# A macaron block on one core: split weights kept and fetched in 48 pieces, and a recurrence stepped per group of four sequences

## The chip, the cores and the metric

The kernel runs on one core of a Trainium2 chip. The metric is the device time of one execution in microseconds (us), lower is better. Three runs of the kernel before were timed; one more execution was profiled, and all rows below come from that one.

## What is computed

Eight sequences of 256 tokens and 256 features go through three residual parts. `_L0_ffn_ref` is a mixture of experts (8 experts of hidden width 176, the best two of a token, plus one shared expert); it runs twice, with the same weights. Between the two runs stands a gated delta rule with 6 heads.

```python
x = x + 0.5 * _L0_ffn_ref(_layernorm(x), gate_w, w1, w2, w3, sw1, sw2, sw3)
x = x + _L0_attn_ref(_layernorm(x), ...)
x = x + 0.5 * _L0_ffn_ref(_layernorm(x), gate_w, w1, w2, w3, sw1, sw2, sw3)

def _step(S, xs):                       # the recurrence inside _L0_attn_ref
    qt, kt, vt, gt, bt = xs
    S = S * jnp.exp(gt)[..., None, None]
    pred = jnp.einsum('bhk,bhkv->bhv', kt, S)
    delta = (vt - pred) * bt[..., None]
    S = S + jnp.einsum('bhk,bhv->bhkv', kt, delta)
    return (S, jnp.einsum('bhk,bhkv->bhv', qt, S))
```

## The kernel before

Every engine has its own instruction list, and the lists are tied together by counting semaphores. The matrix products are made of three passes each: a value is split into a high and a low part, and `acc3` (lines 378 to 380) adds low by high, high by low and high by high.

**Feed-forward, both runs.** A run has NJ = 62 jobs of 128 rows: 46 tiles of rows sorted by expert ("ex") and 16 tiles for the shared expert ("sh"). In run 0 the order is 12 "sh", 46 "ex", 4 "sh"; in run 1 it is 6, 46, 10. A job goes: turn the rows (line 611), up products, `silu` on ScalarE (1009), product on VectorE (1560), turn (648), down products, and for "ex" `result` (1033), which ScalarE copies to `ysb`. SyncE loads the sorted rows (`xin`, line 451, 128 KB) and stores the result (line 457, 128 KB), one of each per job; `load(i)` is queued behind `store(i - 7)`, and TensorE turns the rows two jobs before it multiplies them. GpSimd scatters rows before a run (1282) and gathers results from line 1295. The SBUF of the split weights (w13h, w13l: 128 partitions x 9 experts x 352 columns, two tiles each; w2h, w2l: 88 partitions x 9 x 256, two each) is reused by the attention, so in run 0 `keep` copies these 8 tiles to DRAM. It is called by ScalarE at the end of jobs 20, 23, ..., 41 (jobs counted from 0), one whole tile each. VectorE waits for all copies after its last combine of run 0.

**Attention chunks.** After the projections, the recurrence is taken in NC = 8 chunks of 32 steps. The sequences form NG = 2 groups of four (four sequences on the 128 partitions). The loop of TensorE per chunk c issues, in this order: `predict` (line 809, 96 products of 32x32 by 64 columns), `within` of chunk c-1 (815, 96), `turn` (825), `turn_scores`, `deltas` (837, 96), `across` of group 0 (844, 48), a wait for `dlt`, `update` (849, 96), `turn_rows` (867), `project_out` of chunk c-2 (36 products of `acc3`), `across` of group 1 (48) and `scores`. The chain from chunk to chunk is: `predict`, then on VectorE `tmpR` (1793) and `R` (1795), then `deltas`, then `dlt` on ScalarE (1173), then `update`, then on VectorE `S` (1824), and `predict` of the next chunk. Each of these steps handles both groups at once, and each semaphore (`r_ok`, `R_ok`, `d_ok`, `dlt_ok`, `su_ok`, `S_ok`) counts one per chunk.

**Bringing the weights back.** `bring_back` on SyncE waits for progress of the chunk loop and then fetches whole tiles, as soon as the attention is done with the SBUF below: w13h0 (line 423), w13l1 (425), the four tiles of w2 (429), w13h1 and w13l0 (433). Run 1 begins with a wait for all of them.

Of the kernel before, what the change touches and what calls it, by code (L numbers as in the profile page):

```python
# [15 lines left out]
P = 128  # L16
# [58 lines left out]
LATE = 3  # L75
LN2 = 3
# [58 lines left out]
def macaron(nc, x, wq, wk, wv, wg, wa, wb, wo, cwq, cwk, cwv, a_log, dt_bias, nw, gate_w,  # L135
# [187 lines left out]
    UPS = [-(-(i + 1) * W13B // (4 * NG * FEAT)) for i in range(3)] + [-(-W13B // (4 * NG * VD))]  # L323
    DOWNS = -(-W2B // (4 * NG * H * CH))
# [74 lines left out]
    def _(sp):  # L399
# [19 lines left out]
        def bring_back():  # L419
            t = ffn[1]  # L420
            ups = [("w13h", 0), ("w13h", 1), ("w13l", 0)]
            sp.wait_ge(s["ot_ok"], NG * UPS[0])
            sp.dma_start(t["w13h"][0][:, :, :].bitcast(F32), kept["w13h"][0]).then_inc(s["back13"], 16)
            sp.wait_ge(s["on_ok"], UPS[3])
            sp.dma_start(t["w13l"][1][:, :, :].bitcast(F32), kept["w13l"][1]).then_inc(s["back13"], 16)
            sp.wait_ge(s["o_ok"], DOWNS)
            for name in ("w2h", "w2l"):
                for k in range(2):
                    sp.dma_start(t[name][k][:, :, :].bitcast(F32), kept[name][k]).then_inc(s["back2"], 16)
            for i in (1, 2):  # L430
                name, k = ups[i]
                sp.wait_ge(s["ot_ok"], NG * UPS[i])
                sp.dma_start(t[name][k][:, :, :].bitcast(F32), kept[name][k]).then_inc(s["back13"], 16)
# [109 lines left out]
    def _(pe):  # L543
# [49 lines left out]
        def feed_forward(f):  # L593
# [21 lines left out]
            def up(q):  # L615
                kind, i = JOBS[f][q]
                if q == 0 and f == 0:
                    pe.wait_ge(s["wlo_sh"], 1)
                if q == 0 and f == 1:
                    pe.wait_ge(s["back13"], 16 * 4)  # L620
# [31 lines left out]
            def down(q):  # L652
# [3 lines left out]
                if q == 0 and f == 1:  # L656
                    pe.wait_ge(s["back2"], 16 * 4)
                    pe.wait_ge(s["wo_ev"], NT)
# [131 lines left out]
        def chunk_steps():  # L790
# [39 lines left out]
            def deltas(c):  # L830
                pe.wait_ge(s["R_ok"], c + 1)
# [4 lines left out]
                for g, h, r, v in each():  # L836
                    mm = pe.matmul(ps[r, 2 + g, v], tt[r, (c * NG + g) * H + h, :], R[r, g, v],  # L837
                                   start=True, stop=True)
# [8 lines left out]
            def update(c):  # L847
                for g, h, r, v in each():
# [12 lines left out]
            def turn_rows(c):  # L861
                pe.wait_ge(s["l2_xn"], NG * (c + 1))
                if c + LN2 >= NC:
                    pe.wait_ge(s["dlt_ok"], NC)
# [22 lines left out]
            for c in range(NC + LN2 + 1):  # L887
                if 0 < c < NC:
                    predict(c)
# [43 lines left out]
    def _(act):  # L933
# [61 lines left out]
        def keep(name, k):  # L995

            act.wait_ge(s["wlo_sh"], 2)
            act.wait_ge(s["wlo_p"], PAIRS - LATE + 1)
            act.wait_ge(s["wlo_v"], LATE + 1)
            act.dma_start(kept[name][k], ffn[0][name][k][:, :, :].bitcast(F32)).then_inc(s["kept_ok"], 16)  # L1000

        def feed_forward(f):
# [35 lines left out]
            for q in range(NJ + 2):  # L1038
# [12 lines left out]
                for i, (name, k) in enumerate(itertools.product(("w13h", "w13l", "w2h", "w2l"), range(2))):  # L1051
                    if f == 0 and q == FIRST[0][0] + 8 + 3 * i:
                        keep(name, k)
# [99 lines left out]
        def chunk_steps():  # L1153
            flat = "p n h -> p (n h)"

            def outputs(c):
                act.wait_ge(s["o_ok"], c + 1)
                act.wait_ge(s["R_ok"], c + 1)
# [253 lines left out]
    def _(v):  # L1412
# [140 lines left out]
        def feed_forward(f):  # L1553
# [79 lines left out]
            if f == 0:  # L1633
                v.wait_ge(s["kept_ok"], 16 * 8)
# [145 lines left out]
        def chunk_steps():  # L1780
# [4 lines left out]
            def residues(c):  # L1785

                vb = qkv[:, c * NG:(c + 1) * NG, 2 * QK:FEAT]
                if c == 0:
                    v.tensor_copy(R[:, :, :], vb).then_inc(s["R_ok"], 1)  # L1789
                    return  # L1790
                v.wait_ge(s["r_ok"], c)
                bg = small["bG"][:, c * NG:(c + 1) * NG, :].unsqueeze(3).broadcast_to((P, NG, H, DV))
                link(v.tensor_tensor(tmpR[:, :, :].rearrange(heads, h=H),
                                     ps[:, 0:2, 0:VD].rearrange(heads, h=H), bg, ALU.mult))
                v.tensor_tensor(R[:, :, :], vb, tmpR[:, :, :], ALU.subtract).then_inc(s["R_ok"], 1)
                if c < NC - 1:
# [12 lines left out]
            def mean_square(c):  # L1809
# [4 lines left out]
                v.wait_ge(s["R_ok"], min(c + 2, NC))  # L1814
# [4 lines left out]
            def state(c):  # L1819
                v.wait_ge(s["su_ok"], c + 1)  # L1820
                if c == 0:
                    v.tensor_copy(S[:, 1, :, :], ps[:, 0:2, 0:VD]).then_inc(s["S_ok"], 1)
                else:
                    v.tensor_tensor(S[:, (c + 1) % 2, :, :], tmpS[:, :, :], ps[:, 0:2, 0:VD], ALU.add).then_inc(s["S_ok"], 1)
# [125 lines left out]
```

## Time and profile before

| | |
|---|---|
| median of 3 runs | 760.14 us (757.71 to 769.13) |
| the profiled execution, its own time | 756.58 us |
| its span, first to last instruction | 754.8 us |
| TensorE busy, share of the span | 68% |
| VectorE, ScalarE, GpSimd busy | 63%, 38%, 33% |
| mean granted TensorE clock | 0.831 |

The span is what the engines' instructions cover; the remaining 1.8 us of the profiled execution lie around it. A busy share is an average over very different stages, so what a change is worth has to be read from the stage that it touches. In the rows below, the last bracket of a timeline row is the engine's idle time just before that instruction and what ended it; "issue" there means that the profile shows nothing that the engine waited for. In rows of engines, PEld is the weight load of TensorE, ACT is ScalarE, DVE VectorE, POOL GpSimd, SP SyncE, and a q behind a name means its queue of instructions.

### The profile page before, as it was taken

To read this page: it belongs to the slowest core of one execution; us is meant where nothing else is said; L and a number is where in the kernel's file an instruction comes from. 1 tells how busy PE (TensorE), PEld (TensorE's weight loads), DVE (VectorE), ACT (ScalarE), POOL (GpSimd) and SP (SyncE) were. 2 spreads that over 40 slices of the span, in tenths; PEclk is the share of its full clock that TensorE was granted. 3 is DMA by queue.
4 is the path that set the end of the run, shared out by engine and by line. 5 is a ranking of instruction groups with operands and counts; after the bars stand their busy time and mean duration, and the time that the engine had idled before them with its cause. 6 is when DMAs were issued, how large, how long until landed. Compare 5 with 4: busy or idle time off the path is not lost.

```text
span 754.8 us, 18518 instructions
## 1 busy us (share of the span) xinstructions
PE 511.6 (68%) x7054; PEld 461.6 (61%) x7054; DVE 474.6 (63%) x984; ACT 288.7 (38%) x716; POOL 248.3 (33%) x231
## 2 busy tenths in 40 slices
PE   2778988679922899574200077877575779999993
PEld 1268977579911798443200066766465569999992
DVE  5888533237656468899799336858367375446665
ACT  4552544335504588930100021223152425555540
POOL 1558500044073100299199900000003543005135
PEclk9879989879965799878755569989895689999996
DMA  9983577476230000002500550023822324437435
GB/s 232 316 317 123 169 257 264 135 205 188 94 90 21 1 1 2 0 2 38 132 0 0 124 46 5 4 89 110 186 87 93 105 67 163 124 118 210 134 91 161
DMA packets 76312, 85.01 MB, mean 113 GB/s; under 512 B 33748, under 2 KB 68996, under 8 KB 74244
## 3 DMA queue, kind: packets, MB, share of 16 engines
q1 hardware_dynamic: 66536, 54.76, 25.8%
q0 software_dynamic: 6144, 16.79, 6.9%
q10 hardware_dynamic: 3548, 12.28, 5.2%
q8 instruction: 60, 0.98, 0.6%
q14 instruction: 24, 0.20, 0.1%
HBM read 42.35 MB, written 41.45 MB: 111 GB/s over the span
## 4 chain that ended last, share of the span: by engine, by line
PE 48%; DVE 18%; POOL 10%; DMA 10%; issue 9%; ACT 4%; SPq 1%; DVEq 0%; POOLq 0%; ACTq 0%
PE ps L378 11%; PE ps L379 10%; PE ps L380 10%; DMA xin<-sorted_x 6%; POOL yg L1295 3%; PE ps L648 3%; PE ps L611 3%; POOL U L1380 3%; POOL tmpP L1374 3%; PE ps L849 2%; PE ps L837 2%; DVE ysum L1641 2%; PE ps L809 2%; DMA yg<-sorted_y,posi 1%; PE ps L815 1%
## 5 line engine op out<-in xcount | busy, mean ns | idle before, releaser
L1282 POOL DMA_INDIRECT sorted_x<-xn,posi x64 | 67.1, 1049 | 181.6 <-DVE posi L1541 163.0
L1295 POOL DMA_INDIRECT yg<-sorted_y,posi x64 | 61.7, 964 | 195.3 <-DMA sorted_y<-ysb 156.9
L1560 DVE TENSOR_TENSOR a<-sil,ps 128x176 f32<-128x176 f32 x124 | 41.7, 336 | 116.5 <-ACT sil L1009 115.2
L378 PE MATMUL ps<-w2h,al 88*128 (+1 forms) x248 | 83.7, 338 | 0.8 <-DVE al L1573 0.8
L1009 ACT ACTIVATE sil<-ps 128x176 f32<-128x176 f32 x124 | 39.4, 318 | 109.6 <-PE ps L380 109.5
L378 PE MATMUL ps<-w13h,xl 128*128 (+1 forms) x216 | 73.6, 341 | 8.2 <-issue 7.6
L380 PE MATMUL ps<-w13h,xh 128*128 (+1 forms) x216 | 72.7, 337 | 0.0
L379 PE MATMUL ps<-w13l,xh 128*128 (+1 forms) x216 | 72.6, 336 | 0.0
L379 PE MATMUL ps<-w2l,ah 88*128 (+1 forms) x248 | 72.4, 292 | 0.0
L380 PE MATMUL ps<-w2h,ah 88*128 (+1 forms) x248 | 72.0, 290 | 0.0
L837 PE MATMUL ps<-R,tt 32*32 32x64 f32 x768 | 15.0, 228 | 73.4 <-DVE R L1789 69.0
L837 PEld LDWEIGHTS ps<-R,tt 32*32 32x32 f32 x768 | 13.1, 113 | 75.0 <-issue 75.0
L648 PE MATMUL ps<-ident,a 128*88 128x128 f32 x248 | 50.5, 287 | 10.7 <-DVE a L1560 10.7
L1566 DVE TENSOR_TENSOR xl<-ps,xh 128x256 fp32r<-128x256 f32 x108 | 45.8, 424 | 16.7 <-ACT xh L1017 15.6
L1573 DVE TENSOR_TENSOR al<-ps,ah 88x256 fp32r<-88x256 f32 x124 | 51.1, 412 | 1.2 <-ACT ah L1024 0.8
L378 PEld LDWEIGHTS ps<-w2h,al 88*128 88x128 f32 x248 | 49.9, 201 | 3.1 <-DVE al L1573 2.8
L1024 ACT CAST ah<-ps 88x256 fp32r<-88x256 f32 x124 | 46.1, 372 | 12.5 <-PE ps L648 12.0
L379 PEld LDWEIGHTS ps<-w2l,ah 88*128 88x128 f32 x248 | 50.0, 202 | 0.0
L380 PEld LDWEIGHTS ps<-w2h,ah 88*128 88x128 f32 x248 | 49.5, 200 | 0.0
L378 PEld LDWEIGHTS ps<-w13h,xl 128*128 128x128 f32 x216 | 43.1, 200 | 9.3 <-issue 9.2
L1033 ACT COPY ysb<-ps 128x256 f32<-128x256 f32 x92 | 34.3, 373 | 30.6 <-PE ps L380 30.3
L611 PE MATMUL ps<-ident,xin 128*128 128x128 f32 x184 | 37.2, 285 | 12.9 <-DMA xin<-sorted_x 12.9
(232 smaller groups left out, 1382.4 us busy)
## 6 DMA issues: line engine op xcount, KB each, us to landing
xin<-sorted_x SPq DMA_DIRECT2D x92, 128.0 KB
sorted_y<-ysb SPq DMA_DIRECT2D x92, 128.0 KB
sorted_x<-zero SPq DMA_DIRECT2D x8, 736.0 KB, 14.2
kept_w13h<-w13h ACTq DMA_DIRECT2D x2, 1584.0 KB
kept_w13l<-w13l ACTq DMA_DIRECT2D x2, 1584.0 KB
w13h<-kept_w13h SPq DMA_DIRECT2D x2, 1584.0 KB, 17.1
w13l<-kept_w13l SPq DMA_DIRECT2D x2, 1584.0 KB, 6.8
r<-in_L_ffn_w_dram SPq DMA_DIRECT2D x16, 176.0 KB, 5.5
```

The source lines that it names most:

```text
L378: pe.matmul(dst, ll, rh, start=start, stop=False, **kw)
L379: pe.matmul(dst, lh, rl, start=False, stop=False, **kw)
L380: return pe.matmul(dst, lh, rh, start=False, stop=stop, **kw)
L611: mm = pe.transpose(ps[:, 2 + x_ % 2, k * P:(k + 1) * P], rows[:, k * P:(k + 1) * P], ident[:, C_ID:C_ID + P])
L648: mm = pe.transpose(ps[0:HH, 4 + q % 2, k * P:(k + 1) * P], t["a"][:, q % 2, k * HH:(k + 1) * HH], ident[:, C_ID:C_ID + P])
L837: mm = pe.matmul(ps[r, 2 + g, v], tt[r, (c * NG + g) * H + h, :], R[r, g, v], start=True, stop=True)
L1024: act.copy(t["ah"][:, q % 2, :, :], ps[0:HH, 4 + q % 2, 0:D].rearrange("p (k t) -> p k t", k=2)).then_inc(s["ah_ok"], 1)
L1282: pool.indirect_dma_start(sorted_x[g][:, :], bass.IndirectOffsetOnAxis(ap=ffn[f]["posi"][:, g, n * TOP + k:n * TOP + k + 1], axis=0), rows ...
L1295: pool.indirect_dma_start(t["yg"][:, slot % GR, :], None, sorted_y[g][:, :], bass.IndirectOffsetOnAxis(ap=ffn[f]["posi"][:, g, n * TOP + k ...
L1560: v.tensor_tensor(t["a"][:, q % 2, :], t["sil"][:, q % 2, :], ps[:, q % 2, HID:UP], ALU.mult).then_inc(s["a_ok"], 1)
L1566: v.tensor_tensor(t["xl"][:, x_ % XS, :, :], ps[:, 2 + x_ % 2, 0:D].rearrange("p (k t) -> p k t", k=KD), t["xh"][:, x_ % XS, :, :].bitcast ...
L1573: v.tensor_tensor(t["al"][:, q % 2, :, :], ps[0:HH, 4 + q % 2, 0:D].rearrange("p (k t) -> p k t", k=2), t["ah"][:, q % 2, :, :].bitcast(F3 ...
```

## The change

It has two parts. First, each of the 8 copies out and 8 copies back becomes several: the w13 tiles go by expert (36 pieces of 128 rows of 1,408 bytes, 176 KB), the w2 tiles by three experts (12 pieces of 88 rows of 3,072 bytes, 264 KB). `keep(i)` is called by ScalarE at the end of each job 14 to 61, one piece per job. `bring_back` walks through the 8 chunks and fetches at each the pieces whose place the attention has left. Second, the six links of the chunk chain are issued per group, and their semaphores count two per chunk. `within` and `update` now hold their own waits for `dlt_ok`; the wait that stood between `across` and `update` is gone. In `bring_back`, the waits on `d_ok` and `su_ok` are written with c + 2, while these semaphores now count two per chunk.

```diff
+KEPT = 4 * NE + 4 * 3
         def bring_back():
-            t = ffn[1]
             ups = [("w13h", 0), ("w13h", 1), ("w13l", 0)]
-            sp.wait_ge(s["ot_ok"], NG * UPS[0])
-            sp.dma_start(t["w13h"][0][:, :, :].bitcast(F32), kept["w13h"][0]).then_inc(s["back13"], 16)
...
+            downs = [("w2h", 0), ("w2h", 1), ("w2l", 0), ("w2l", 1)]
+            def fetch_up(name, k, e):
+                sp.dma_start(ffn[1][name][k][:, e, :].bitcast(F32), kept[name][k][:, e, :]).then_inc(s["back13"], 16)
+            def fetch_down(name, k, c):
+                es = slice(c // 2 * 3, c // 2 * 3 + 3)
+                sp.dma_start(ffn[1][name][k][:, es, :].bitcast(F32), kept[name][k][:, es, :]).then_inc(s["back2"], 16)
+            for c in range(NC):
+                sp.wait_ge(s["o_ok"], c + 1)
+                if c in (1, 3, 5):
+                    fetch_down(*downs[0], c)
+                    fetch_down(*downs[1], c)
+                if c > 0:
+                    sp.wait_ge(s["ot_ok"], NG * c)
+                    mine = [i for i in range(3 * NE) if ((i + 1) * UP - 1) // (NG * FEAT) == c - 1]
+                    for i in mine[:2]:
+                        fetch_up(*ups[i // NE], i % NE)
+                    sp.wait_ge(s["d_ok"], min(c + 2, NC))
+                    for i in mine[2:3]:
+                        fetch_up(*ups[i // NE], i % NE)
+                    sp.wait_ge(s["su_ok"], min(c + 2, NC - 1))
+                    for i in mine[3:]:
+                        fetch_up(*ups[i // NE], i % NE)
+                if c in (1, 3, 5):
+                    fetch_down(*downs[2], c)
+                    fetch_down(*downs[3], c)
+                sp.wait_ge(s["on_ok"], c + 1)
+                for e in range(NE):
+                    if ((e + 1) * UP - 1) // (NG * VD) == c:
+                        fetch_up("w13l", 1, e)
...
-            def predict(c):
-                pe.wait_ge(s["S_ok"], c)
-                for g, h, r, v in each():
+            def predict(c, g):
+                pe.wait_ge(s["S_ok"], NG * (c - 1) + g + 1)
+                for g, h, r, v in each([g]):
...
             def within(c):
+                pe.wait_ge(s["dlt_ok"], NG * (c + 1))
...
-                    deltas(c)
+                    deltas(c, 0)
+                    deltas(c, 1)
                     if c > 0:
                         across(c, 0)
-                    pe.wait_ge(s["dlt_ok"], c + 1)
                 if c < NC - 1:
-                    update(c)
+                    update(c, 0)
+                    update(c, 1)
...
-        def keep(name, k):
-            act.wait_ge(s["wlo_sh"], 2)
-            act.wait_ge(s["wlo_p"], PAIRS - LATE + 1)
-            act.wait_ge(s["wlo_v"], LATE + 1)
-            act.dma_start(kept[name][k], ffn[0][name][k][:, :, :].bitcast(F32)).then_inc(s["kept_ok"], 16)
+        def keep(i):
+            if i == 0:
+                ... (the same three waits)
+            name, k = (("w13h", "w13l") if i < 4 * NE else ("w2h", "w2l"))[i % 4 // 2], i % 2
+            es = slice(i // 4, i // 4 + 1) if i < 4 * NE else slice((i - 4 * NE) // 4 * 3, (i - 4 * NE) // 4 * 3 + 3)
+            act.dma_start(kept[name][k][:, es, :], ffn[0][name][k][:, es, :].bitcast(F32)).then_inc(s["kept_ok"], 16)
...
-                    if f == 0 and q == FIRST[0][0] + 8 + 3 * i:
-                        keep(name, k)
+                if f == 0 and 0 <= q - FIRST[0][0] - 2 < KEPT:
+                    keep(q - FIRST[0][0] - 2)
...
-                act.wait_ge(s["d_ok"], c + 1)
-                act.copy(dlt[:, :, :], ps[:, 2:4, 0:VD]).then_inc(s["dlt_ok"], 1)
+                for g in range(NG):
+                    act.wait_ge(s["d_ok"], NG * c + g + 1)
+                    act.copy(dlt[:, g, :], ps[:, 2 + g, 0:VD]).then_inc(s["dlt_ok"], 1)
...
             def residues(c):
-                v.wait_ge(s["r_ok"], c)
...
+                for g in range(NG):
...
+                    v.wait_ge(s["r_ok"], NG * (c - 1) + g + 1)
+                    link(v.tensor_tensor(tmpR[:, g, :]..., ps[:, g, 0:VD]..., small["bG"][:, n, :]..., ALU.mult))
+                    v.tensor_tensor(R[:, g, :], vb, tmpR[:, g, :], ALU.subtract).then_inc(s["R_ok"], 1)
...
             def state(c):
-                    v.tensor_tensor(S[:, (c + 1) % 2, :, :], tmpS[:, :, :], ps[:, 0:2, 0:VD], ALU.add).then_inc(s["S_ok"], 1)
+                for g in range(NG):
+                    v.wait_ge(s["su_ok"], NG * c + g + 1)
+                        v.tensor_tensor(S[:, (c + 1) % 2, g, :], tmpS[:, g, :], ps[:, g, 0:VD],
+                                        ALU.add).then_inc(s["S_ok"], 1)
```

## Rows read from the trace of the kernel before

**Rows 1.** The page: the chain that ended last, share of the span by engine.

```profile
PE 48%; DVE 18%; POOL 10%; DMA 10%; issue 9%; ACT 4%; SPq 1%; DVEq 0%; POOLq 0%; ACTq 0%
```

**Rows 2.** Windows of run 0: stretch, length, busy time of the engines, granted clock, DMA share, GB/s.

```profile
75.60:96.80 21.20, 21.20 (x163) 20.98 (x161) 10.91 (x32) 11.58 (x38) 9.43 (x10) 1.00 0.57 197
98.90:175.80 76.90, 58.30 (x354) 55.63 (x355) 25.90 (x71) 28.96 (x88) 9.61 (x10) 0.82 0.64 205
175.80:188.00 12.20, 12.20 (x95) 12.09 (x94) 9.22 (x27) 7.40 (x24) 5.72 (x6) 1.00 0.59 178
188.00:198.00 10.00, 10.00 (x78) 9.89 (x78) 7.91 (x23) 5.79 (x19) 0.00 (x0) 1.00 0.40 126
```

**Rows 3.** Timeline of TensorE in run 0: two stalls of the stretch; the register loads in run 1.

```profile
102.09 0.69 PE L611 MATMUL ps<-ident,xin 128*128 128x128 f32 x2 [3.21 <-DMA xin<-sorted_x]
...
138.53 0.66 PE L378 MATMUL ps<-w13h,xl 128*128 x1 [5.72 <-issue]
...
667.81 0.42 PE L378 MATMUL ps<-w13h,xl 128*128 x1 [1.16 <-issue]
```

**Rows 4.** The chain in order of time, one of seven long xin loads in run 0.

```profile
94.49 7.56 DMA xin<-sorted_x
```

**Rows 5.** Windows of the chunk loop, columns as in rows 2; the last five are chunks 3 to 7.

```profile
434.00:444.00 10.00, 6.29 (x204) 5.60 (x208) 1.04 (x2) 0.80 (x1) 0.23 (x1) 0.50 1.00 83
470.80:486.30 15.50, 12.39 (x530) 10.83 (x518) 12.48 (x26) 4.31 (x10) 0.00 (x0) 1.00 0.02 5
486.30:506.30 20.00, 14.73 (x518) 13.04 (x516) 12.44 (x27) 4.67 (x11) 0.00 (x0) 0.83 0.24 84
506.30:521.40 15.10, 12.63 (x518) 11.10 (x516) 10.72 (x21) 4.57 (x11) 0.00 (x0) 1.00 0.08 17
521.40:547.50 26.10, 14.81 (x518) 12.95 (x516) 12.62 (x28) 4.67 (x11) 0.00 (x0) 0.87 0.81 207
547.50:560.80 13.30, 10.75 (x422) 9.42 (x420) 9.31 (x18) 4.57 (x11) 0.00 (x0) 1.00 0.21 77
```

**Rows 6.** Timeline of ScalarE and SyncE: a copy out, the silu behind it, a load's issue.

```profile
130.81 0.55 ACTq L1000 DMA_DIRECT2D kept_w2h<-w2h  x1
131.70 0.32 ACT L1009 ACTIVATE sil<-ps 128x176 f32<-128x176 f32 x1 [0.59 <-PE ps L380]
...
134.69 2.00 SPq L451 DMA_DIRECT2D xin<-sorted_x  x1
```

**Rows 7.** Timeline, TensorE in the chunk loop: four of 18 idle times (issue); one fetch.

```profile
440.93 1.70 PE L849 MATMUL ps<-dlt,qkv 32*32 32x64 f32 x52 [1.52 <-issue]
...
459.85 0.36 PE L815 MATMUL ps<-dlt,dec 32*32 32x64 f32 x11 [1.74 <-issue]
...
490.81 0.34 SPq L423 DMA_DIRECT2D w13h<-kept_w13h  x1
...
498.71 1.60 PE L849 MATMUL ps<-dlt,qkv 32*32 32x64 f32 x50 [4.03 <-issue]
...
537.05 2.55 PE L849 MATMUL ps<-dlt,qkv 32*32 32x64 f32 x83 [6.17 <-issue]
```

**Rows 8.** Timeline of TensorE: waits on the chain itself, in chunks 0, 1 and 6.

```profile
437.92 1.49 PE L849 MATMUL ps<-dlt,qkv 32*32 32x64 f32 x44 [0.90 <-ACT dlt L1173]
...
443.69 2.78 PE L809 MATMUL ps<-S,kT 32*32 32x64 f32 x96 [1.06 <-DVE S L1822]
...
526.24 0.64 PE L837 MATMUL ps<-R,tt 32*32 32x64 f32 x29 [0.53 <-DVE sc L1868]
```

**Rows 9.** Groups by line: half and full width (busy us, mean ns).

```profile
L1805 DVE TENSOR_TENSOR ol<-ps,oh 128x384 fp32r<-128x384 f32 x16 | 8.1, 550 | 1.9 <-ACT oh L1168 1.8
...
L1793 DVE TENSOR_TENSOR tmpR<-ps,sm_bG 128x768 f32<-128x768 f32 x7 | 6.7, 957 | 10.1 <-PE ps L809 10.1
L1173 ACT COPY dlt<-ps 128x768 f32<-128x768 f32 x8 | 6.4, 799 | 82.4 <-PE ps L837 82.4
```

**Rows 10.** Timeline of TensorE: the first up product of run 1.

```profile
596.73 0.63 PE L378 MATMUL ps<-w13h,xl 128*128 128x352 f32 x1 [0.59 <-DVE xl L1566]
```

More of the change, by code:

```diff
@@ L322, in macaron @@
     t1 = weights(1, [Q0, Q0 + W13B, Q0 + 2 * W13B, G0], [BR + i * SL for i in range(4)])
-    UPS = [-(-(i + 1) * W13B // (4 * NG * FEAT)) for i in range(3)] + [-(-W13B // (4 * NG * VD))]
-    DOWNS = -(-W2B // (4 * NG * H * CH))
     xn2 = at("xn2", 16 * KB, [P, NT, D])
@@ L419, in bring_back @@
         def bring_back():
-            t = ffn[1]
             ups = [("w13h", 0), ("w13h", 1), ("w13l", 0)]
-            sp.wait_ge(s["ot_ok"], NG * UPS[0])
-            sp.dma_start(t["w13h"][0][:, :, :].bitcast(F32), kept["w13h"][0]).then_inc(s["back13"], 16)
[L424 to L429, printed above, removed]
@@ L619, in up @@
                 if q == 0 and f == 1:
-                    pe.wait_ge(s["back13"], 16 * 4)
+                    pe.wait_ge(s["back13"], 16 * 4 * NE)
                     pe.wait_ge(s["posi_ok"], NG + 1)
@@ L656, in down @@
                 if q == 0 and f == 1:
-                    pe.wait_ge(s["back2"], 16 * 4)
+                    pe.wait_ge(s["back2"], 16 * 4 * 3)
                     pe.wait_ge(s["wo_ev"], NT)
@@ L828, in turn, with deltas @@
                     mm.then_inc(s["ot_ok"], 1)
-            def deltas(c):
-                pe.wait_ge(s["R_ok"], c + 1)
+            def deltas(c, g):
+                pe.wait_ge(s["R_ok"], NG * c + g + 1)
                 if c > LN2:
@@ L835, in deltas @@
                     pe.wait_ge(s["inv_r"], 16 * NQ)
-                for g, h, r, v in each():
+                for g, h, r, v in each([g]):
                     mm = pe.matmul(ps[r, 2 + g, v], tt[r, (c * NG + g) * H + h, :], R[r, g, v],
@@ L845, in across, with update @@
                               start=(h == 0), stop=False, skip_group_check=True)
-            def update(c):
-                for g, h, r, v in each():
+            def update(c, g):
+                pe.wait_ge(s["dlt_ok"], NG * c + g + 1)
+                for g, h, r, v in each([g]):
                     mm = pe.matmul(ps[r, g, v], qkv[r, c * NG + g, QK + h * DK:QK + (h + 1) * DK],
@@ L863, in turn_rows @@
                 if c + LN2 >= NC:
-                    pe.wait_ge(s["dlt_ok"], NC)
+                    pe.wait_ge(s["dlt_ok"], NG * NC)
                 for g in range(NG):
@@ L888, in chunk_steps @@
                 if 0 < c < NC:
-                    predict(c)
+                    predict(c, 0)
+                    predict(c, 1)
                 if 0 < c <= NC:
@@ L1050, in feed_forward @@
                     high_down(q - 2)
-                for i, (name, k) in enumerate(itertools.product(("w13h", "w13l", "w2h", "w2l"), range(2))):
-                    if f == 0 and q == FIRST[0][0] + 8 + 3 * i:
-                        keep(name, k)
+                if f == 0 and 0 <= q - FIRST[0][0] - 2 < KEPT:
+                    keep(q - FIRST[0][0] - 2)
         def store_results():
@@ L1157, in outputs @@
                 act.wait_ge(s["o_ok"], c + 1)
-                act.wait_ge(s["R_ok"], c + 1)
+                act.wait_ge(s["R_ok"], NG * (c + 1))
                 for g in range(NG):
@@ L1633, in feed_forward @@
             if f == 0:
-                v.wait_ge(s["kept_ok"], 16 * 8)
+                v.wait_ge(s["kept_ok"], 16 * KEPT)
                 v.sem_inc(s["moe_ok"], 1)
@@ L1785, in residues @@
             def residues(c):
[L1787 to L1790, printed above, removed]
-                v.wait_ge(s["r_ok"], c)
[L1792 to L1796, printed above, removed]
+                for g in range(NG):
+                    n = c * NG + g
+                    vb = qkv[:, n, 2 * QK:FEAT]
+                    if c == 0:
+                        v.tensor_copy(R[:, g, :], vb).then_inc(s["R_ok"], 1)
+                        continue
+                    v.wait_ge(s["r_ok"], NG * (c - 1) + g + 1)
+                    link(v.tensor_tensor(tmpR[:, g, :].rearrange("p (h d) -> p h d", h=H),
+                                         ps[:, g, 0:VD].rearrange("p (h d) -> p h d", h=H),
+                                         small["bG"][:, n, :].unsqueeze(2).broadcast_to((P, H, DV)), ALU.mult))
+                    v.tensor_tensor(R[:, g, :], vb, tmpR[:, g, :], ALU.subtract).then_inc(s["R_ok"], 1)
+                if 0 < c < NC - 1:
                     gt = ge[:, 2, :].rearrange("p (n h) -> p n h", h=H)[:, c * NG:(c + 1) * NG, :].unsqueeze(3).broadcast_to(
@@ L1819, in state @@
             def state(c):
[L1820 to L1823, printed above, removed]
-                    v.tensor_tensor(S[:, (c + 1) % 2, :, :], tmpS[:, :, :], ps[:, 0:2, 0:VD], ALU.add).then_inc(s["S_ok"], 1)
+                for g in range(NG):
+                    v.wait_ge(s["su_ok"], NG * c + g + 1)
+                    if c == 0:
+                        v.tensor_copy(S[:, 1, g, :], ps[:, g, 0:VD]).then_inc(s["S_ok"], 1)
+                    else:
+                        v.tensor_tensor(S[:, (c + 1) % 2, g, :], tmpS[:, g, :], ps[:, g, 0:VD],
+                                        ALU.add).then_inc(s["S_ok"], 1)
             def normalize(c):
```

9 lines of the change are left out of this document (4 added, 5 removed).

## The prediction

> **What bounds the kernel now.** I read first the chain of work that ended last, by engine [rows 1]: TensorE holds 48% of it, but 10% is time in which a DMA was awaited and 9% is "issue", time in which TensorE waited for nothing that the profile shows. These two are the shares that a change of transfers could reach. To see where they lie I cut run 0 and the chunk loop into windows.
>
> Run 0 [rows 2]: a job of the expert part has 16 matrix products (6 up, 6 down, 2 and 2 turns). From 75.6 to 96.8 us ten jobs took 21.2 us, 2.12 each, and TensorE never stopped at a granted clock of 1.00 (2.4 GHz). Between 98.9 and 175.8 lie 22 jobs (354 products) in 76.9 us, at a mean clock of 0.82, so part of it at the lower level (1.2 GHz). From 188 on the pace is clean again. By the code the whole-tile copies leave at the ends of jobs 20 to 41, which is this stretch. Inside it TensorE stands still for xin (3.21 us before 102.09) and, at the job that loads registers with the expert numbers, 5.72 us for "issue"; the same loads in run 1, where no copy flies, cost 1.16 [rows 3]. The chain shows seven xin loads of 5.5 to 8.5 us; the first is issued at 94.49, just after the first copy, and takes 7.56 [rows 4].
>
> In the chunk loop the same thing happens to whatever feeds TensorE its instructions. Chunks 3 and 5, with 5 and 17 GB/s of traffic, take 15.5 and 15.1 us. Chunk 4, into which the first tile's fetch falls, takes 20.0, and chunk 6, with five tiles in flight at 207 GB/s, 26.1 [rows 5].
>
> **Copies out in pieces.** What goes: 22 jobs at 2.12 would be 46.6 us, so the stretch has 76.9 - 46.6 = 30.3 us too many [rows 2]. About 1.4 of that belong to the register loads and stay (the 1.16 us of run 1 and its wake) [rows 3]. Of the other 28.9 the question is how much stays because 9.5 MB still have to go out, now in 48 jobs. In a tile copy a DMA engine moves rows of 12,672 bytes, in a piece rows of 1,408 or 3,072; a load of xin has rows of 1,024. If xin waits for one foreign row per own row, as 7.56 us with whole tiles suggests, the wait shrinks by four to nine times, well inside the lead of some 4.4 us that a load has (issued at 94.49, it was missed from 98.9 on) [rows 3, 4]. As for room: a w13 piece per job is 180,224 bytes in 2.12 us, 85 GB/s. Xin and stores alone fill 0.40 of the DMA engines at 126 GB/s (188 to 198), so 85 GB/s more are about 0.27; beside gathers (175.8 to 188, clean pace) the sum is 0.59 + 0.27 = 0.86 [rows 2]. The eight gathers that GpSimd sends at once at the start are the tightest 10 us. I leave 2 us for them (0 to 10): saving 27 us, bounds 19 to 30.
>
> What it adds: 40 more issues on ScalarE. One copy's issue takes 0.55 us at 130.81 (the other seven 0.29 to 0.35). Queued behind it is the next job's silu, which starts at 131.70 and still idled 0.59 before, waiting for TensorE [rows 6]. So 0.89 us are free in each job and the issue costs nothing. If that cover went (issues can take long: SyncE's at 134.69 took 2.00 with tiles in flight), each job would lose the rest; that is a rival below. VectorE's wait for all copies comes after the combines near 230 us, the last piece goes out at job 61: no cost.
>
> The Trainium skill speaks against the pieces: its page "DMA: Bandwidth & Descriptors" (section "Bandwidth") wants transfers of 1 MiB or more for three quarters of the peak. By it 176 KB a piece wastes engine time, and the sum would be that of the third rival. The trace does not agree here: 128 KB loads and stores, two a job, run at clean pace with 0.40 of the engines.
>
> **Bringing back in pieces.** What goes: against the mean of chunks 3 and 5, 15.3 us, chunk 4 has 4.7 and chunk 6 has 10.8 us too many, 15.5 together; clocks of 0.83 and 0.87 instead of 1.00 are part of it [rows 5]. The core of it is one idle time each, 4.03 us before 498.71, after a tile's fetch was issued at 490.81, and 6.17 before 537.05; idle times of that kind are there without traffic too, 1.74 before 459.85 [rows 7]. What comes: all 9.5 MB now move inside the loop (before, 1.6 MB came after it), and spread over chunks 2 to 8 of the loop. Because `d_ok` and `su_ok` now count two per chunk, waits for c + 2 are long met when SyncE reaches them: the four or five w13 pieces of a chunk leave together, with four w2 pieces in three of the chunks. Nothing waits behind `bring_back` on SyncE but run 1's sorted rows, needed later. The extra cost per fetch under small rows has no row of its own. From below, zero or a little less: from 434 to 444 us the loads of `tt`, runs of 128 bytes, filled the DMA engines to 1.00, and the idle time in there was 1.52 us, less than the quiet 1.74 [rows 5, 7]. From above, pieces hurt like tiles: 15.5 us for the 7.0 MB that moved in chunks 4 and 6 (84 GB/s by 20.0 us, 207 by 26.1) is 2.2 us per MB, and 9.5 MB give 21, so 5.5 lost instead of 15.5 won [rows 5]. Scaled by row length (1,408 and 3,072 to 12,672), 6.3 MB and 3.2 MB give 1.6 + 1.7, about 3 us; I take that, as the 434 row is nearer to it than the tiles: saving 12.5, bounds -5.5 to 15.5.
>
> The Trainium skill's page "Runtime: NRT & Kernel Launch" (section "Instruction fetch mechanics") has instructions streamed in blocks whose change is mostly hidden. By it these idle times would not be fetches, and the second rival holds; that 4.03 and 6.17 us fall behind fetched tiles speaks against it.
>
> **The chain per group.** It can only win where TensorE waits for the chain: 0.90 us for `dlt` and 1.06 for `S` in chunk 0; after that `within` and `turn` cover `tmpR` and `R`, and `project_out`, `across` and `scores` cover `S`. What remains per chunk is a wait of about 0.2 for `dlt` (four times) and, in chunks 4 to 7, 0.36 to 0.53 for `sc`, which stands behind `R` and `tmpS` on VectorE, and 0.3 for `xlo` twice (the two of chunk 0 and one of the four of `sc` stand in [rows 8]). Sum 1.96 + 0.9 + 1.75 + 0.6 = 5.2 us at most. The price: 384 columns take 0.55 us where 768 take 0.957, so 0.14 per pair, 21 pairs, 3.0 us; on ScalarE, by the same ratio, 2 x 0.46 - 0.80 = 0.12, eight times, 1.0 [rows 9]. All on the path that would be 4.0 us lost; but the first half starts half a `predict` (0.77 us) earlier, so most is hidden. `update` of group 1 is queued behind its own `dlt` wait, with 48 products of group 0 ahead of it as cover. I take 3.5 us saved, bounds -4.0 to 5.2.
>
> **The end of the attention and run 1** stay: run 1 starts at 596.73 on VectorE's `xl` and not on a fetch [rows 10], and the last piece is now one of 176 KB, due some 30 us earlier.
>
> Sum: 756.6 - 27 - 12.5 - 3.5 = 713.6 us for a profiled execution. The median of the runs stood 3.6 above it; the stalls that go are what varies with traffic, so I add 1.4: **715 us**, own range 705 (756.6 less 30, 15.5 and 5.2) to 724.
>
> **Rivals.** *The idle times of the loop stay*: TensorE's "issue" time depends on bytes or on something else than row length; with pieces in every chunk it is then paid in each. 713.6 + 12.5 = 726, and with the upper bound 732. For it: 1.74 us occur with no traffic at all. *Xin still comes late around the gathers*: 10 us stay in run 0, 722 to 726. For it: the 0.86 above, before the eight gathers. *The pieces do not do what they are for*: total bytes decide, both stalls stay; 713.6 + 27 + 18 = 759, no change. Against it: 197 GB/s of short rows at clean pace from 75.6 to 96.8 [rows 2]. *Slower*: issues on ScalarE become as long as SyncE's 2.00 us, since both engines now issue in the same job; 2.00 - 0.89 = 1.1 us by 46 jobs is 51 us, which eats the gain (765); from about 2.3 us per issue it is 65 us and 778, over 2% slower. Against it: eight issues of 0.29 to 0.55 among the largest transfers.
>
> **How the numbers follow.** Forecast 0.62, idle times stay 0.20, late xin 0.10, no effect 0.05, slower 0.03. Runs of this kernel differ by more than 1%, so about 2% (745 us) is what a measurement can tell. The first three are faster by more than that: 0.92; within 0.05; slower 0.03. The range for 8 in 10 goes from 704 to the upper end of the second case, 734.
>
> **What the changed profile would show.** Right: the expert jobs at 2.12 us throughout, with a clock near 1.00, no xin in the chain for over 4 us, ScalarE's issues under 0.6; chunks 4 and 6 at 15 to 16 us with no idle time over 2 us; `S` and `dlt` absent from TensorE's waits in chunk 0. Wrong: idle times of 3 us or more now in every chunk, or silu waiting behind an issue. My number fails most easily by the size of the remaining fetch cost.

## The result and the profile after

The changed kernel takes **731.58 us** (median of 4 runs, 727.84 to 735.09); the kernel before, run beside it, 760.83 (4 runs, 757.71 to 769.13). The ratio is 0.963, 95% interval 0.956 to 0.970: faster by some 29 us, where 45 were forecast. The time lies inside the range, and at the time of the second rival (726, upper bound 732). The profiled execution took 732.49 us. Ratios here and below compare undisturbed runs, so they need not equal the quotient of two medians.

The two profiled executions differ by 24 us. Cut at the same pieces of work (the 24th, 46th and 62nd `silu`, called jobs 24, 46 and 62 from here on, the first `deltas`, the first and the seventh `predict`), the difference is: up to job 24 +3.4, jobs 24 to 46 -26.8, jobs 46 to 62 +2.4, from there to the first `deltas` +1.6, chunk 0 -2.8, the six chunks from the first to the seventh `predict` -0.8, the rest of the attention and run 1 +0.1, the end -1.3. One term of the sum arrived whole, one hardly at all. The +3.4 up to job 24 is no effect of the change: all profiled executions of this study, whatever the kernel, reach job 24 at either 97.5 to 99.5 or 102.0 to 103.6 us (before 98.9, after 102.4; the full change with other counts in e1 97.5, and e3, whose run 0 is that of the kernel before, 102.3). The traces show what parts them. In six of the seven late ones TensorE waits 1.9 to 3.3 us for the first sorted rows near 70 us, before any copy leaves, and the granted clock from 69 to 75 us is 0.65 to 0.75; in the early ones that wait is absent and the clock is 1.00. The seventh, e11, misses later loads.

The chain that ended last, after, share of the span by engine (answers to [rows 1]):

```profile
PE 51%; DVE 13%; POOL 11%; DMA 9%; issue 8%; SPq 5%; ACT 3%; POOLq 0%; DVEq 0%; ACTq 0%
```

DMA and "issue", the two shares that the change aimed at, fell only from 10% and 9% to 9% and 8% of a shorter span.

**Run 0**, windows of jobs 24 to 46 and of jobs 46 to 62, columns as in [rows 2]:

```profile
102.30:152.40 50.10, 47.40 (x355) 46.15 (x353) 24.57 (x71) 27.33 (x88) 9.61 (x10) 1.00 0.71 219
152.40:187.60 35.20, 33.57 (x249) 32.15 (x247) 22.91 (x64) 18.39 (x58) 5.73 (x6) 1.00 0.75 227
```

The same 22 jobs as in the second window of [rows 2] now take 50.1 us instead of 76.9, at a clock of 1.00 instead of 0.82, with slightly more traffic (219 GB/s instead of 205). The stalls inside them, timeline of TensorE (answers to [rows 3]):

```profile
126.42 0.42 PE L377 MATMUL ps<-w13h,xl 128*128 x1 [1.79 <-issue]
...
143.30 0.44 PE L631 MATMUL ps<-ident,xin 128*128 128x128 f32 x2 [0.78 <-DMA xin<-sorted_x]
...
169.06 0.44 PE L631 MATMUL ps<-ident,xin 128*128 128x128 f32 x2 [1.29 <-DMA xin<-sorted_x]
```

The register loads cost 1.79 (5.72 before), and xin is missed by about one microsecond instead of three. But it is still missed, also behind job 46 beside the eight gathers, where nothing was missed before: the chain in order of time has these loads, the last row being two of them (answers to [rows 4]):

```profile
138.13 5.13 DMA xin<-sorted_x
145.50 4.48 DMA xin<-sorted_x
160.83 10.65 DMA xin<-sorted_x x2
```

The 35.2 us of jobs 46 to 62 are one execution's: the ten kernels with these copies out (after, e1, e2 and e4 to e10) take 33.2 to 40.2 there, against 32.8 before and 33.9 in e3.

One of ScalarE's issues and the silu behind it (answers to [rows 6]):

```profile
141.61 0.33 ACTq L1027 DMA_DIRECT2D kept_w13l<-w13l  x1
142.56 0.32 ACT L1036 ACTIVATE sil<-ps 128x176 f32<-128x176 f32 x1 [0.59 <-PE ps L379]
```

The silu still idles 0.59 us for TensorE: the issue is hidden. All 48 issues take 0.29 to 0.55 us.

**The chunk loop**, windows from `predict` to `predict`, chunks 1 to 6 (answers to [rows 5]), and their sum:

```profile
421.50:435.10 13.60, 8.23 (x488) 7.58 (x484) 8.17 (x14) 3.31 (x6) 0.00 (x0) 0.94 0.03 6
435.10:454.50 19.40, 13.77 (x520) 12.64 (x516) 10.74 (x19) 2.80 (x7) 0.00 (x0) 0.82 0.48 127
454.50:470.50 16.00, 12.15 (x532) 10.81 (x521) 11.93 (x26) 4.47 (x11) 0.00 (x0) 1.00 0.21 61
470.50:490.20 19.70, 15.18 (x521) 13.58 (x519) 12.79 (x31) 4.83 (x12) 0.00 (x0) 0.83 0.47 138
490.20:505.30 15.10, 12.27 (x517) 10.95 (x516) 11.13 (x23) 4.82 (x12) 0.00 (x0) 1.00 0.21 58
505.30:524.70 19.40, 14.92 (x518) 13.42 (x518) 12.81 (x30) 4.83 (x12) 0.00 (x0) 0.82 0.37 102
sum 103.20, PE 76.52 PEld 68.99 DVE 67.57 ACT 25.05 POOL 0.00; mean PE 12.75 PEld 11.50 DVE 11.26 ACT 4.18 POOL 0.00
```

The one long chunk of 26 us is gone, but every second chunk now takes 19.4 to 19.7 us at a clock of 0.82 to 0.83: those in which w2 pieces move too. TensorE's idle time in them, and SyncE's issues of two of them (answers to [rows 7]):

```profile
447.45 2.34 PE L871 MATMUL ps<-dlt,qkv 32*32 32x64 f32 x75 [3.73 <-issue]
...
465.14 1.19 PE L871 MATMUL ps<-dlt,qkv 32*32 32x64 f32 x68 [1.74 <-issue]
...
481.98 2.23 PE L871 MATMUL ps<-dlt,qkv 32*32 32x64 f32 x73 [3.17 <-issue]
...
499.75 1.32 PE L871 MATMUL ps<-dlt,qkv 32*32 32x64 f32 x79 [2.39 <-issue]
...
516.56 2.56 PE L871 MATMUL ps<-dlt,qkv 32*32 32x64 f32 x85 [3.49 <-issue]
```

```profile
440.73 1.76 SPq L425 DMA_DIRECT2D w13h<-kept_w13h  x4
442.54 0.78 SPq L429 DMA_DIRECT2D w2l<-kept_w2l  x2
...
474.51 1.18 SPq L429 DMA_DIRECT2D w2h<-kept_w2h  x2
476.04 2.49 SPq L425 DMA_DIRECT2D w13h<-kept_w13h  x5
```

All these pieces leave within three to five microseconds behind `turn`, and the idle time in the next `update` begins about 4 us after the first of them. 75 products in 2.34 us are 31 ns each behind the 3.73 us; 79 in 1.32 are 17 ns each behind 2.39: after the long stop TensorE runs at the lower of its two levels (granted clock 0.50 from 447.5 to 449.7, 1.00 from 499.8 to 501.0). The place is fixed in the program: 75, 68, 73, 79 and 85 products of `update` come behind it in every kernel below with the split chain, and from one idle place of this kind to the next lie 128 products, each with its weight load, or a multiple of that (127 and 255 at times). The page's DMA queues have a kind that fits it:

```profile
q8 instruction: 60, 0.98, 0.6%
```

60 packets of 0.98 MB are 16.3 KB each. So I read these idle times as TensorE waiting for its next block of instructions. The times of q8's packets in the traces bear this out: in all 13 profiled executions, each of the 213 "issue" idle times between the first `deltas` and the seventh `predict` ends 1.2 to 1.7 us after such a packet has landed. They also show what the pieces do. The stop before 447.45 ends 1.40 us after its packet, which took 1.10 us but started only at 444.95, 3.24 us after the stop before it had ended (441.71); in the loops without traffic (e8 and e10 below) it comes 1.0 to 1.7 us after a stop. Queues in the trace after, 441.75 to 444.94, then 444.94 to 447.40 (packets, MB, share of the 16 engines' time; q1 is SyncE's):

```profile
q1 hardware_dynamic: 447, 0.78, 94.8%
```

```profile
q1 hardware_dynamic: 365, 0.59, 78.0%
q8 instruction: 1, 0.02, 2.8%
```

So the block comes late because its transfer starts late, while the pieces fill the DMA engines. Which engine carries it, and what it waits for there, the traces do not show.

### The profile page after: what moved, and what is told of

It reads as the page before. It is cut to its first block, busy times and chain, and to the rows that moved or that the text cites. A ratio compares the mean times of both kernels' runs of the same rounds, so it can differ in the third digit from the quotient of the medians.

```text
span 730.7 us, 18631 instructions
## 1 busy us (share of the span) xinstructions
PE 501.8 (69%) x7054; PEld 455.9 (62%) x7054; DVE 476.6 (65%) x1006; ACT 289.7 (40%) x724; POOL 247.0 (34%) x231
## 3 DMA queue, kind: packets, MB, share of 16 engines
q1 hardware_dynamic: 71936, 54.77, 26.8%
## 4 chain that ended last, share of the span: by engine, by line
PE 51%; DVE 13%; POOL 11%; DMA 9%; issue 8%; SPq 5%; ACT 3%; POOLq 0%; DVEq 0%; ACTq 0%
PE ps L377 11%; PE ps L378 11%; PE ps L379 11%; PE ps L631 3%; DMA xin<-sorted_x 3%; PE ps L668 3%; POOL U L1407 3%; POOL tmpP L1401 3%; DMA sorted_x<-zero 2%; POOL yg L1322 2%; PE ps L871 2%; PE ps L858 2%; DVE ysum L1668 2%; POOL sorted_x L1309 2%; SPq L406 2%
## 5 line engine op out<-in xcount | busy, mean ns | idle before, releaser
L1587 DVE TENSOR_TENSOR a<-sil,ps 128x176 f32<-128x176 f32 x124 | 41.5, 335 | 107.4 <-ACT sil L1036 107.4
L377 PE MATMUL ps<-w2h,al 88*128 (+1 forms) x248 | 82.0, 331 | 1.0 <-DVE al L1600 1.0
L377 PE MATMUL ps<-w13h,xl 128*128 (+1 forms) x216 | 72.1, 334 | 4.5 <-issue 3.9
L379 PE MATMUL ps<-w13h,xh 128*128 (+1 forms) x216 | 71.0, 329 | 0.0
L377 PEld LDWEIGHTS ps<-w2h,al 88*128 88x128 f32 x248 | 48.4, 195 | 3.0 <-DVE al L1600 2.9
L574 PE MATMUL ps<-ident,xn 128*128 128x128 f32 x64 | 14.2, 393 | 45.9 <-DVE xn L1478 45.0
L1060 ACT COPY ysb<-ps 128x256 f32<-128x256 f32 x92 | 34.3, 373 | 26.8 <-PE ps L379 26.8
## 6 DMA issues: line engine op xcount, KB each, us to landing
sorted_x<-zero SPq DMA_DIRECT2D x8, 736.0 KB, 13.8
```

The source lines that it names most:

```text
L377: pe.matmul(dst, ll, rh, start=start, stop=False, **kw)
L379: return pe.matmul(dst, lh, rh, start=False, stop=stop, **kw)
L1587: v.tensor_tensor(t["a"][:, q % 2, :], t["sil"][:, q % 2, :], ps[:, q % 2, HID:UP], ALU.mult).then_inc(s["a_ok"], 1)
```

## The experiments

The times of each stand beside runs of the kernel before on the same chip (757.0, 759.7 and 757.5 us in the three groups e1 to e4, e5 to e8, e9 to e11). "The stretch" is the time from the first to the seventh `predict` in the profiled execution: 103.9 before, 103.2 after. "To run 1" means up to its first `silu`.

### e1: the counts corrected

```
-                    sp.wait_ge(s["d_ok"], min(c + 2, NC))
+                    sp.wait_ge(s["d_ok"], NG * min(c + 2, NC))
...
-                    sp.wait_ge(s["su_ok"], min(c + 2, NC - 1))
+                    sp.wait_ge(s["su_ok"], NG * min(c + 2, NC - 1))
```

> Changed kernel, but SyncE's waits on d_ok and su_ok in bring_back are multiplied by the two groups, so that the pieces of a chunk wait for the products of that chunk. Timing theory (the pieces of a chunk leave in one burst behind the turn, and the burst falls on the instruction fetch for the dense products of update): the three slow chunks fall from 19.5 to about 16 us, the time from 731.6 to about 721. Bytes theory (idle time follows the bytes moved in the loop, whenever they move): chunks and time stay, 728 to 735.

Measured: 730.03 us (726.03 to 733.63), ratio 0.972 (0.964 to 0.981); stretch 103.0. Timeline of SyncE, then of TensorE:

```profile
433.28 1.22 SPq L429 DMA_DIRECT2D w2h<-kept_w2h  x2
434.54 9.33 SPq L425 DMA_DIRECT2D w13h<-kept_w13h  x4
```

```profile
441.18 2.34 PE L871 MATMUL ps<-dlt,qkv 32*32 32x64 f32 x75 [3.45 <-issue]
```

The waits do pace now (four w13 pieces over 9.33 us instead of 1.76), and nothing is won: two w2 and two w13 pieces still leave right behind `turn`, and the same `update` still stops for 3.45 us. Here too the block's packet starts late, 2.90 us after the stop before. The shorter time that the timing theory expected did not come.

### e2: the pieces alone, e3: the chain alone

e2 has the old chain with the transfers of the change; e3 the old transfers with

```
             def deltas(c):
+                for g in range(NG):
+                    act.wait_ge(s["d_ok"], NG * c + g + 1)
...
-                predict(c)
+                predict(c, 0)
+                predict(c, 1)
```

and the other links likewise.

> Kernel before with the transfers in pieces alone, the chain not split; the waits for c + 2 then mean what they say, since the semaphores count one per chunk. Timing theory: chunks near 15.5 us in the loop, time near 724 (721 plus some 3 for the chain). Bytes theory: near 735, the changed kernel without the gain of the chain.

> Kernel before with the chain per group alone, whole tiles as before. If the chain is worth what chunk 0 shows (2.8 us less up to the first predict), 757 to 758; if the halves also save their waits in later chunks, 755; if the extra instructions on VectorE and ScalarE eat it, 760 or more.

Measured: e2 728.5 us (724.06 to 733.46), ratio 0.969 (0.957 to 0.980), stretch 97.8, jobs 24 to 46 in 49.2. e3 757.69 (10 runs, 748.1 to 771.19), ratio 0.998 (0.992 to 1.004), jobs 24 to 46 in 79.2. e2 lies between the two theories' times. So the pieces are the whole gain, and the split chain is worth nothing that its interval could tell from 0: forecast -3.5 us, measured -1.9 (0.9975 of 757) with an interval of -6.4 to +2.6.

### e4 and e8: no piece inside the loop

Both put one wait ahead of the whole of `bring_back`: e4 for the end of the chunk outputs, e8 for the last `update`.

```
+            sp.wait_ge(s["on_ok"], NC)
             for c in range(NC):
```

```
+            sp.wait_ge(s["su_ok"], NG * (NC - 1))
             for c in range(NC):
```

> Changed kernel, but nothing is fetched before the last normalize of the loop, so the chunk loop has no traffic; run 1 has to wait for 9.5 MB. Both traffic theories: chunks 2 to 6 all at 15 to 16 us, idle times before update under 1.8 us, the stretch from the first to the seventh predict near 89 us instead of 103. If the split chain itself makes the idle times, it stays at 100 or more.

> Changed kernel, nothing is fetched before the last update of the loop; then the same order. The loop is without traffic, so 90 us instead of 103 for the stretch; the 48 us that remain until run 1 hold 9.5 MB at some 200 to 300 GB/s. If nothing there waits: 718 to 720. If the scatter of run 1 or its first loads are held up by the traffic, up to 10 us come back, 722 to 730.

Measured: e4 736.91 us (one run), stretch 90.1, but 73.4 us from the seventh `predict` to run 1 instead of 51.4, since TensorE must wait for the 9.5 MB; even without traffic chunk 2 took 16.9 us at a clock of 0.90, behind a stop of 2.08, chunks 3 to 6 14.5 to 15.0. e8 733.01 (721.26 to 736.76, 4 runs), ratio 0.965 (0.958 to 0.971), stretch 90.4, and 57.1 to run 1. The window over e8's stretch, columns as before:

```profile
417.40:507.80 90.40, 68.16 (x3060) 61.01 (x3052) 66.42 (x135) 25.17 (x60) 0.00 (x0) 0.99 0.04 11
```

This gives the price of the pieces in the loop: 103.2 - 90.4 = 12.8 us, from two executions on either side (103.0 in e1, 90.1 in e4). TensorE's busy time makes 76.52 - 68.16 = 8.4 of it, the same products at a lower clock (0.89 against 0.99 over the stretch), its idle time the other 4.4. The tail takes 5.7 us of the gain back in e8. The other 7 do not show in the ratio (0.965, against 0.963 after), and the median lies above what was expected: the profiled execution, 721.26 us, is the shortest of the four, and why the others are longer is open.

### e5: two thirds of the bytes, e6: short rows

e5 moves the w2 pieces behind the loop (first diff); e6 (second) sends them expert by expert (rows of 1,024 bytes instead of 3,072):

```
-                if c in (1, 3, 5):
-                    fetch_down(*downs[0], c)
-                    fetch_down(*downs[1], c)
...
+            for c in (1, 3, 5):
+                for name, k in downs:
+                    fetch_down(name, k, c)
```

```
-                es = slice(c // 2 * 3, c // 2 * 3 + 3)
...
+                for e in range(c // 2 * 3, c // 2 * 3 + 3):
...
```

> Changed kernel, but the 12 w2 pieces are fetched after the loop; the w13 pieces stay where they are. From the first to the seventh predict the changed kernel takes 103 us, the loop without traffic 90. If only the large bursts hurt (the three slow chunks are those with w2 pieces): 91 to 93 us. If every MB costs the same (5.3 of 8.3 MB stay in the loop): 98.

> Changed kernel with the w2 pieces fetched by one expert, rows of 1,024 bytes instead of 3,072, same bytes at the same places. If the row length sets the wait of a fetch, as the prediction had it, the three slow chunks lose 2 us or more each and the stretch of seven predicts falls from 103 to 97 or less. If bytes or bursts set it, it stays at 101 to 105.

Measured: e5 736.99 us, stretch 101.8; e6 730.39, stretch 100.6 (one run each). Timeline of TensorE in e5, without w2 pieces:

```profile
450.16 1.69 PE L868 MATMUL ps<-dlt,qkv 32*32 32x64 f32 x75 [2.63 <-issue]
...
485.20 2.23 PE L868 MATMUL ps<-dlt,qkv 32*32 32x64 f32 x73 [2.90 <-issue]
...
502.17 2.35 PE L868 MATMUL ps<-dlt,qkv 32*32 32x64 f32 x79 [2.39 <-issue]
```

By its windows (GB/s by length) e5 moves 5.9 MB in the stretch and the changed kernel 9.1, yet 11.4 of the 12.8 us stay: now every chunk from 2 on pays a bit instead of every second one much. Both stretches expected of e5 were missed, and e6's lies between its two. Had the cost followed the bytes, 3.2 of 9.1 MB less would have saved 4.5 us in e5, and by row length, in the prediction's own shares (1.6 for w13, 1.7 for w2), half of the 12.8 would have gone; 1.4 went. In e6 a third should have gone by row length, and 2.6 us went. Each is one execution, so neither scale fits e5, and e6 alone would not rule row length out.

### e7: the same pieces behind `update`

```
...
-                    for i in mine[:2]:
-                        fetch_up(*ups[i // NE], i % NE)
-                    sp.wait_ge(s["d_ok"], min(c + 2, NC))
-                    for i in mine[2:3]:
-                        fetch_up(*ups[i // NE], i % NE)
-                    sp.wait_ge(s["su_ok"], min(c + 2, NC - 1))
-                    for i in mine[3:]:
+                    sp.wait_ge(s["su_ok"], NG * min(c + 2, NC - 1))
+                    for i in mine:
                         fetch_up(*ups[i // NE], i % NE)
...
```

The w2 pieces follow them; only those of the second w13l tile keep their place.

> Changed kernel, all w13 and w2 pieces of a chunk wait for that chunk's update, so that none is issued between turn and update. If the moment decides (a burst ahead of the dense products), idle times before update fall under 2 us, the clock of the slow chunks returns to 1.00, the stretch falls to 92 to 95 and the time to about 721. If bytes decide, the idle times move to predict, within or deltas, the stretch stays near 103 and the time near 731.

Measured: 726.06 us (722.94 to 727.93), ratio 0.953 (0.946 to 0.959); stretch 95.4, and 51.9 from the seventh `predict` to run 1 (51.4 after). Timeline of TensorE, of SyncE, and one window:

```profile
449.05 1.30 PE L863 MATMUL ps<-dlt,qkv 32*32 32x64 f32 x75 [1.53 <-issue]
...
457.05 1.31 PE L828 MATMUL ps<-dlt,dec 32*32 32x64 f32 x77 [1.92 <-issue]
...
480.39 1.24 PE L863 MATMUL ps<-dlt,qkv 32*32 32x64 f32 x73 [1.80 <-issue]
```

```profile
450.44 2.15 SPq L425 DMA_DIRECT2D w13h<-kept_w13h  x4
452.63 0.77 SPq L429 DMA_DIRECT2D w2h<-kept_w2h  x2
```

```profile
485.90:503.60 17.70, 15.11 (x521) 13.46 (x524) 11.87 (x27) 4.92 (x12) 0.00 (x0) 0.81 0.48 139
```

The idle time at the same two products falls from 3.73 and 3.17 to 1.53 and 1.80, the products behind it run at 17 ns, and the stretch is 7.8 us shorter with the same pieces, of which 8.1 MB instead of 9.1 fall into it. e11 below, with the same `bring_back`, took 95.3. The packet of the block awaited before 449.05 started 1.19 us after the stop before (3.24 after). Part moves on: `within`, the place after it, waits up to 1.92, and one chunk still falls to a clock of 0.81. So the stretch just misses the 92 to 95 that the timing theory expected, and the time lies halfway between its 721 and the 731 of the bytes theory.

### e9 and e10: the old chain with e7's and e8's transfers

The edits are those of e7, and e8's one wait, on the kernel of e2, without the factor `NG`.

> The transfers in pieces, all pieces of a chunk behind its update as in the run before last, but the chain not split (the links of the kernel before, one semaphore count per chunk). With the split chain this took 95.4 us from the first to the seventh predict and 726 in all. If the chain per group saves what the prediction gave it outside chunk 0 (1.5 us or more): 97 us or more in the stretch, time 728 to 730. If it is worth nothing or costs something in the later chunks: 92 to 95, time 722 to 726.

> The chain not split, and nothing fetched before the last update, so the loop is without traffic: the price of the split by itself, against 90.4 us with the split chain. If the split saves waits: 92 or more. If its extra instructions cost as much as it saves: 89 to 91. If it costs: 88 or less.

Measured: e9 723.8 us (719.81 to 733.63), ratio 0.953 (0.940 to 0.966), stretch 92.3; e10 720.65 (one run), stretch 86.4:

```profile
418.30:504.70 86.40, 69.52 (x3046) 61.88 (x3046) 63.61 (x116) 24.11 (x54) 0.00 (x0) 0.98 0.05 14
```

Both came out as the last branch of their expectations had it. From the first `deltas` to the seventh `predict`, which takes in chunk 0 (8.7 us unsplit in e10, 6.5 split in e8), the split kernel takes 96.9 us (e8) and the unsplit 95.2 (e10); in the pair e7 and e9 it is 101.6 and 100.2, in e1 and e2, which also differ by the split alone, 109.9 and 105.1. (With whole tiles it is the other way, 107.4 in e3 against 113.3 before; each pair is two single executions.) Beside the pieces, then, the 2.2 us that splitting wins in chunk 0 are more than given back later. Where, TensorE's timeline shows; first e8, then e10, the same two updates:

```profile
457.20 1.19 PE L872 MATMUL ps<-dlt,qkv 32*32 32x64 f32 x68 [1.74 <-issue]
...
472.12 1.24 PE L872 MATMUL ps<-dlt,qkv 32*32 32x64 f32 x73 [1.53 <-issue]
```

```profile
453.03 0.64 PE L870 MATMUL ps<-dlt,qkv 32*32 32x64 f32 x29 [0.22 <-ACT dlt L1196]
454.63 1.19 PE L870 MATMUL ps<-dlt,qkv 32*32 32x64 f32 x67 [0.96 <-issue]
...
467.94 0.54 PE L870 MATMUL ps<-dlt,qkv 32*32 32x64 f32 x24 [0.25 <-ACT dlt L1196]
469.50 1.21 PE L870 MATMUL ps<-dlt,qkv 32*32 32x64 f32 x72 [1.01 <-issue]
```

Unsplit, TensorE waits 0.22 for `dlt` and 0.96 at the block; split, it does not wait for `dlt` and stands 1.74 at the block. From the first `deltas` to the seventh `predict`, all "issue" idle sums to 12.2 us in e10 and 22.0 in e8, the waits for other engines to 7.3 and 1.3, and TensorE's busy time to 75.6 and 73.5: the split took 6.0 us of waits away, and 9.8 us of "issue" came.

### e11: e7 with the w2 pieces sent out first

```
-            name, k = (("w13h", "w13l") if i < 4 * NE else ("w2h", "w2l"))[i % 4 // 2], i % 2
+            name, k = (("w2h", "w2l") if i < 12 else ("w13h", "w13l"))[i % 4 // 2], i % 2
...
```

so that the small pieces fall beside the eight gathers.

> Split chain, pieces behind the update, and in run 0 the 12 w2 pieces (rows of 3,072 bytes) go out first, at jobs 14 to 25, before any gather, the w13 pieces after them. In the changed kernel jobs 46 to 62 take 35.2 us where they took 32.8 before. If the long rows beside the gathers make xin late there: 33 us, time some 2 to 5 below 726. If pieces of any length beside gathers do: 35 to 40 as now, time unchanged.

Measured: 731.05 us (723.26 to 734.18), ratio 0.964 (0.954 to 0.974). Jobs 46 to 62 took 34.2 us, within the 33.2 to 40.2 that the other order gives, and xin is missed at the front, beside the larger pieces: 1.04 us before 86.04 and 1.74 before 95.45, where the others miss 0.43 at most. No gain that these runs show; that the tight place moves with the larger pieces rests on one execution.

## Why the prediction was right and wrong

The time fell inside the range by its upper end, which had been drawn for the second rival; the forecast's own range ended at 724. So the hit is that rival's, and of the forecast one term of three is right. Of the signs named beforehand, ScalarE's issues stayed under 0.6 us, and `S` and `dlt` left TensorE's waits in chunk 0. But the expert jobs took 2.28 us instead of 2.12, the chain still has xin loads of over 4 us, and chunks 4 and 6 took 19.7 and 19.4 us, with idle times of 3.17 and 3.49.

**Copies out: right in size, and the runs agree with the mechanism.** Forecast 27 us; 26.8 came in jobs 24 to 46, and 2.4 went back behind them. That xin did not wait for room stands: there is more traffic in the window than before, and the clock is 1.00. That it waited behind long foreign rows is not shown by itself, since a piece is also a ninth or a third of a tile and the pieces leave one per job; no run sent short rows in a burst, or long rows in small pieces. Nor did all loads become short: the usual one took 2.5 us in jobs 24 to 46 (median of 11 whose landing the trace has; 4.75 of 12 with whole tiles, e3), but the longest of these jobs in the chain 5.1, against 8.5 before. The issues on ScalarE cost nothing, as the slower rival's condition (2.0 us each) never came. What I had allowed beside the gathers (2 us, 0 to 10) holds the 2.4, and the spread from one execution to the next (33.2 to 40.2) fills most of its range. By the Trainium skill's rule for 1 MiB transfers ("DMA: Bandwidth & Descriptors", section "Bandwidth") the pieces should have cost; here they won 26.8 us beside small loads, and the DMA engines moved nearly as much for their busy time as with tiles (219 GB/s at 0.71, 205 at 0.64).

**Bringing back: the step that failed** is "Scaled by row length (1,408 and 3,072 to 12,672), 6.3 MB and 3.2 MB give 1.6 + 1.7, about 3 us". The pieces cost 12.8 us (103.2 against e8's 90.4), and the saving was 0.8 instead of 12.5. (The step had a slip besides, too small to matter: a whole tile of w2 has rows of 9,216 bytes, not 12,672, and with them its sum would be some 3.9 us.) e5 fits neither row length nor bytes as the scale, and e7 shows what decides, for 7.8 of the 12.8: the moment. I had written that the pieces of a chunk leave together behind `turn`, and did not ask what TensorE does next; it is `deltas` and `update`, and there TensorE needs new instructions. The row on which I leaned (434 us, DMA engines at 1.00, idle 1.52) had a single such place in it. And I priced the idle time alone; the lower clock behind it is the larger part, 8.4 of 12.8. That row was no proof of little cost: TensorE stood 1.52 us in it under full DMA engines, but the loads there were runs of 128 bytes. The second rival named the right outcome and, with "something else than row length", the right half of the cause.

The Trainium skill's page "Runtime: NRT & Kernel Launch" (section "Instruction fetch mechanics") has instruction blocks of 16 KiB, 256 instructions, with their change mostly hidden. The spacing of the idle places and q8's 16.3 KB packets agree; "mostly hidden" does not: even in e8's quiet loop such a place costs up to 1.84 us. So the prediction's doubt, that by this page the idle times would not be fetches, is answered by q8's landings.

**The chain: the size was off, inside its bounds.** -3.5 forecast, -1.9 (-6.4 to +2.6) measured alone, which cannot tell a gain from none; beside the pieces the three pairs above give +1.4 to +4.8 in the loop. (The bound of 5.2 had one wait too few: `dlt` is waited for five times after chunk 0, not four, so it was 5.4.) In chunk 0 `S` and `dlt` did leave TensorE's waits. But the price was not the half-width work of VectorE that I had weighed: a wait that goes is replaced by a longer stop at the next instruction block (6.0 us of waits against 9.8 of "issue"). That the stop lengthens because TensorE gets there sooner is argued from e8 and e10, not tried by itself; the split also adds waits to TensorE's instructions, which moves the blocks a little (68 products behind the place instead of 67).

Open: why one stop lowers the clock and another of the same length does not (2.39 us did in e5 and not after); why the first sorted rows come late in about half of the executions; why e8's ratio shows nothing of the other 7 us; and the 5.0 us that the pieces still cost in e7. That the idle times are instruction blocks rests on the spacing, the packets' landings and e7. No run moved the blocks.

## What to carry to other kernels

Cut a large background copy into pieces that go out one per unit of work: small loads beside it then come nearly on time, and the many issues cost nothing here (26.8 us less over 22 jobs). When such pieces are placed by waits, choose the moment by what TensorE runs next: here a stretch of dense small products stood still for new instructions, and longer when pieces left just ahead, and letting them go behind it helped (e7: 7.8 us less). Before splitting a chain of dependencies, look at whether the wait is followed by an idle time of "issue" that will take its place.

## What was not expected of the hardware

- Dense 32x32 products stop TensorE at places fixed in the program, 128 products with their 128 weight loads apart or a multiple of that: up to 1.84 us each without other traffic in e8 (2.08 in e4), 2.4 to 3.7 in the changed kernel with pieces leaving shortly ahead. Each such stop ends 1.2 to 1.7 us after a 16 KB packet of q8 has landed, and where pieces fly the packet itself starts late (3.24 us after the stop before, instead of 1.0 to 1.7).
- After such a stop the granted clock can fall, so that products take 31 ns instead of 17 and a chunk's TensorE work 13.8 to 15.2 us, against 10.8 to 12.3 in the same chunks of e8.
- 79 GB/s of copies in rows of 1,408 bytes (one piece per job of 2.28 us), beside loads and stores, left the expert jobs at full clock with the DMA engines 0.71 busy (219 GB/s), where whole tiles at 0.64 (205 GB/s) had cost a third of the stretch.
